# Expert routing moved from a stage of its own into the image loop

### Which function is being tuned?

```
h = tok(x)                                   # three Haar levels, gated bands
h = h + splat_attn(layernorm(h))
f = layernorm(h)
x4 = f + attn(layernorm(f) * g1 + b1) @ Wo   # 16 heads of 16
m = layernorm(x4) * g2 + b2                  # 4096 rows of 256
wts, idx = top_k(softmax(m @ Wg), 2); wts /= sum(wts)
ye[e] = gelu(m @ W1[e] + b1e[e]) @ W2[e] + b2e[e]     # 256 -> 1024 -> 256
out = h + x4 + sum over the two experts of wts * ye
```

### What was edited?

Routing is done per image, two rounds behind attention: POOL finds the two best experts of each row (`choose_experts`), PE ranks the rows within each expert by two small products and keeps running counts, ACT takes one exponential, and POOL computes each row's slot (`place_tokens`) and scatters the row, with token number, expert and weights appended, to its expert's region in DRAM. `h2` is stored straight into the output, and `x4` is added to it by an accumulating DMA that POOL issues. Behind the loop only the tile table is built. The expert stage loads a tile with one plain DMA; a partly filled last tile of an expert is shifted back, and its repeated rows are skipped by index. The output rows are gathered, the weighted expert result is added, and they are scattered back, each tile after the tile before. The combining stage is gone.

```diff
-    m_dram = dram("m_rows", [T, 2 * D], F16)
-    y_dram = dram("y_rows", [2 * T + NSLOT, D], F32)
+    slots = dram("slot_rows", [E * REGION, ROW // 2], I32)
+    out_rows = out.rearrange("i s d -> (i s) d")
...
     def store_h2(i):
...
+            sp.dma_start(img(out_rows)[i], h2).then_inc(h2_stored.sem, 16)
...
+        def load_tokens(j):
+            row = sp.value_load(trow[0:1, bass.ds(j, 1)], min_val=0, max_val=E * REGION - TT)
...
+            sp.dma_start(xg_i, slots[bass.ds(row, TT)].rearrange("(t p) d -> p t d", p=P)).then_inc(x_in.sem, 16)
...
+        def add_residual(i):
+            x4_ready.wait(pool, i, 1)
+            h2_stored.wait(pool, i, 1, alone=passed_pool)
+            pool.dma_start(img(out_rows)[i], x4, accum_op=ALU.add).then_inc(x4_added.sem, 16)
+
+        def choose_experts(i):
+            logit_read.wait(pool, i, 1)
...
+            pairs = [P, NS, E, E]
+            link(g.tensor_tensor(above[:], lg[:].unsqueeze(2).broadcast_to(pairs), lg[:].unsqueeze(3).broadcast_to(pairs), ALU.subtract), alone=passed_pool)
+            g.tensor_scalar(tied[:], above[:], 0.0, None, ALU.is_equal)
+            link(g.tensor_scalar(above[:], above[:], 0.0, None, ALU.is_gt))
+            link(g.tensor_tensor(tied[:], tied[:], lower[:].unsqueeze(1).broadcast_to(pairs), ALU.mult))
+            link(g.tensor_tensor(above[:], above[:], tied[:], ALU.add))
...
+            g.tensor_tensor(gap2[:], picked[:, 1, :, 2], picked[:, 0, :, 2], ALU.subtract).then_inc(chosen_ready.sem, 1)
...
+        def place_tokens(i):
+            ranks = ebase[:].unsqueeze(1).broadcast_to([P, NS, E])
+            gate_exp.wait(pool, i, 1)
+            rank_read.wait(pool, i, 1)
...
+            link(g.tensor_copy(pos_u[:], posf[:]), alone=passed_pool)
+            for t in range(NS):
+                for k in range(2):
+                    g.indirect_dma_start(slots, bass.IndirectOffsetOnAxis(ap=pos_u[:, k, t:t + 1], axis=0), mhl_i[:, t, :], None).then_inc(slots_written.sem, 16)
...
             if b_:
                 weights(i, 1, w1hi, w1lo)
+            if m_:
+                choose_experts(i - 2)
+            if b_:
                 weights(i, 2, w2hi, w2lo)
+            if m_:
+                place_tokens(i - 2)
             if a_:
                 inv_std(i + 1, 1)
                 inv_std(i + 1, 2)
             if c_:
-                expert_inputs(i - 1)
+                add_residual(i - 1)
+                expert_inputs(i - 1, first=not m_)
...
+        def add_rows(j, first=False):
+            idx_ready.wait(pool, j, 1)
+            if not first:
+                y_out.wait(pool, j - 1, 2, alone=passed_pool)
+            g.tensor_copy(sidx, idx_all[:, bass.ds(j * 2, 2)]).then_inc(sidx_ready.sem, 1)
+            sidx_ready.wait(pool, j, 1, alone=passed_pool)
             for t in range(2):
+                g.indirect_dma_start(og[:, t, :], None, out_rows, bass.IndirectOffsetOnAxis(ap=sidx[:, t:t + 1], axis=0),
+                                     bounds_check=T - 1, oob_is_err=False).then_inc(og_in.sem, 16)
+            y_ready.wait(pool, j, 1, alone=passed_pool)
             for t in range(2):
+                g.indirect_dma_start(out_rows, bass.IndirectOffsetOnAxis(ap=sidx[:, t:t + 1], axis=0), ys[:, t, :], None,
+                                     bounds_check=T - 1, oob_is_err=False).then_inc(y_out.sem, 16)
...
         def rows_out(j, e):
+            og_in.wait(dve, j, 2)
             down_done.wait(dve, j, 1)
-            y_free.wait_before(dve, j, 1)
             for t in range(2):
                 last = v.scalar_tensor_tensor(ys[:, t, :], acc[:, 2 * t, :], 1.0 / WS, b2e[:, bass.ds(e * D, D)], ALU.mult, ALU.add)
+            y_half.sig(last)
+            y_half.wait(dve, j, 1)
+            for t in range(2):
+                last = v.scalar_tensor_tensor(ys[:, t, :], ys[:, t, :], w_all[:, bass.ds(j * 2 + t, 1)], og[:, t, :], ALU.mult, ALU.add)
             y_ready.sig(last)
...
+        def router_ranks(i):
+            chosen_ready.wait(pe, i, 1)
+            t_.matmul(px[:, 256:256 + 2 * E], tri16[:], chosen[:].rearrange("p t e -> p (t e)"), start=True, stop=False)
+            rank_psum.sig(t_.matmul(px[:, 256:256 + 2 * E], ones16[:], before[:].rearrange("p t e -> p (t e)"), start=False, stop=True))
```

More of the change, by code:

```diff
@@ L39 @@
 NCOL = NSLOT // P
+ROW = 2 * D + 8
+SKIP = 1 << 20
+REGION = T + TT
 EPS = 1e-5
@@ L234, in build @@
     cT = sb("cT", [P, NC, K])
-    lall = sb("lall", [P, 2 * B, E])
+    te = lambda name, dt=F32: sb(name, [P, NS, E], dt)
+    lg, place, rk = (te(n) for n in ("lg", "place", "rk"))
+    above, tied, lower = sb("above", [P, NS, E, E]), sb("tied", [P, NS, E, E]), sb("lower", [P, E, E])
+    picked = sb("picked", [P, 3, NS, E])
+    masks = sb("masks", [P, 2, NS, E])
+    chosen, before = te("chosen", F16), te("before", F16)
+    ie, ebase = sb("ie", [P, E]), sb("ebase", [P, E])
+    gap2, e2, den, gate1 = (sb(n, [P, NS]) for n in ("gap2", "e2", "den", "gate1"))
+    one2, minus1, tokf = (sb(n, [P, NS]) for n in ("one2", "minus1", "tokf"))
+    posf, pos_u = sb("posf", [P, 2, NS]), sb("pos_u", [P, 2, NS], U32)
+    toki = sb("toki", [P, NS], I32)
     at[0] = 0
@@ L242, in build @@
     rt = lambda n: wk(n)
[L243 to L251, removed]
+    count, ntile, tbase, tend = (rt(E) for _ in range(4))
     cmp = rt(E * 16)
-    tcmp = rt(NT * E)
-    tef = rt(NT)
+    sq = rt(E * E)
+    tcmp, thot = rt(NT * E), rt(NT * E)
+    tef, trow_f, tbase_t, tcount_t, tnom, tskip = (rt(NT) for _ in range(6))
     iota_i = rt(P).bitcast(I32)
     iota_f = rt(P)
[L257 to L274, removed]
+    jstep, jtile = rt(16), rt(NT)
+    pos_i, pos_f = rt(2).bitcast(I32), rt(2)
+    inv_f = rt(NCOL)
     assert at[0] <= at_x4
     at[0] = E * D + E * FC + P // 2
-    xg = v3(wk(512).bitcast(F16), 2)
+    xg_w = wk(ROW)
+    xg = v3(xg_w.bitcast(F16), 2)
+    xmeta = v3(xg_w, 2)[:, :, D:D + 4]
+    xg_i = v3(xg_w.bitcast(I32), 2)
+    xtok = xg_i[:, :, D]
     xT_hi = v3(wk(256).bitcast(F16), 2)
@@ L283, in build @@
     ys = v3(wk(512), 2)
[L285 to L291, removed]
+    og = v3(wk(512), 2)
+    tex, trow = wk(NT).bitcast(I32)[0:1, :], wk(NT).bitcast(I32)[0:1, :]
+    inv, idx_all, w_all = wk(NCOL).bitcast(I32), wk(NCOL).bitcast(U32), wk(NCOL)
+    tef_all = wk(NT)
+    sidx, wsel = wk(2).bitcast(U32), wk(2)
+    assert at[0] <= at_x4
     img = lambda d: d.rearrange("(i t p) d -> i p t d", t=NS, p=P)
@@ L316, in build, with cnt @@
     C = {}
-    def cnt(name, per=1, unit=1):
-        C[name] = Count(sem(name), per, unit)
+    def cnt(name, per=1, unit=1, opened=True):
+        C[name] = Count(sem(name), per, unit, opened)
         return C[name]
@@ L436, in _ @@
             sp.dma_start(dst, a[name].partition_broadcast(P)).then_inc(dwt_w_ld, 16)
+        sp.wait_ge(mhl_zero, 1)
+        for e in range(E):
+            sp.dma_start(slots[e * REGION:e * REGION + TT].rearrange("(t p) d -> p t d", p=P), mhl_i).then_inc(pads_written, 16)
         with sp.Fori(0, NG - 1) as g:
@@ L475, in _ @@
         store_h2(0)
-        run_images_late(sp, image_round)
-        for c in (*c_in, y_free, res_in):
-            c.open(sp)
+        run_images(sp, image_round)
         sp.wait_ge(img_done_pe, 1)
@@ L485, in _ @@
                      allow_slow_non_contiguous=True).then_inc(r_ld, 16)
-        for c in (h2_stored, x4_stored, mhl_stored):
-            c.wait(sp, B - 1, 1)
         sp.wait_ge(route_done, 1)
[L489 to L530, removed]
+        slots_written.wait(sp, B - 1, 4)
+        def load_tokens(j):
+            row = sp.value_load(trow[0:1, bass.ds(j, 1)], min_val=0, max_val=E * REGION - TT)
+            xT_psum.wait_before(sp, j, 1, alone=passed_sp)
+            x_taken.wait_before(sp, j, 1, alone=passed_sp)
+            sp.dma_start(xg_i, slots[bass.ds(row, TT)].rearrange("(t p) d -> p t d", p=P)).then_inc(x_in.sem, 16)
+        with sp.Fori(0, NT) as j:
+            load_tokens(j)
     @block.gpsimd
@@ new lines, in place_tokens @@
+        def place_tokens(i):
+            ranks = ebase[:].unsqueeze(1).broadcast_to([P, NS, E])
+            gate_exp.wait(pool, i, 1)
+            rank_read.wait(pool, i, 1)
+            pool_p.start(pool, i)
+            link = pool_p.link
+            g.tensor_tensor(before[:, 0, :], before[:, 1, :], chosen[:, 1, :], ALU.add)
+            g.tensor_tensor(den[:], e2[:], one2[:], ALU.add)
+            g.tensor_scalar(tokf[:], tokf[:], float(S), None, ALU.add)
+            link(g.tensor_tensor(rk[:], rk[:], ranks, ALU.add))
+            g.tensor_tensor(gate1[:], den[:], minus1[:], ALU.pow)
+            g.tensor_copy(meta_i, tokf[:])
+            link(g.tensor_tensor(masks[:], masks[:], rk[:].unsqueeze(1).broadcast_to([P, 2, NS, E]), ALU.mult))
+            g.tensor_tensor(meta[:, :, 3], e2[:], gate1[:], ALU.mult)
+            link(g.tensor_tensor(masks[:, :, :, 0:4], masks[:, :, :, 0:4], masks[:, :, :, 4:8], ALU.add))
```

(145 more changed lines are left out.)

255 lines of the change are left out of this document (116 added, 139 removed).

### What does the profiler show before the change?

The page is one execution under the profiler, slowest core; times in us unless marked ns, Lnnn a source line. Parts: engine busy times, 40 slices in busy tenths (PEclk is TensorE's granted clock), DMA queues, the critical chain, the costliest instruction groups (busy, mean ns, idle before and its releaser), DMA issues.

```text
span 1323.7 us, 27807 instructions
## 1 busy us (share of the span) xinstructions
PE 978.7 (74%) x8438; PEld 734.3 (55%) x8439; DVE 882.1 (67%) x1728; ACT 428.9 (32%) x830; POOL 557.9 (42%) x545
## 2 busy tenths in 40 slices
PE   0001488888888888888888732699999999999940
PEld 0000255555554555555445522589999999999930
DVE  5999768887887888878887658244444444444427
ACT  0100034444544444444444411233333333333300
POOL 6111133555353345544534423255555555555420
PEclk9999689999998999999999965799999999999975
DMA  8111111121111111111111030122222222221129
GB/s 214 63 63 40 61 52 35 46 64 63 63 48 55 63 49 38 63 63 56 55 55 55 32 57 0 40 72 72 71 71 71 70 73 72 67 76 56 40 92 313
DMA packets 70472, 89.74 MB, mean 68 GB/s; under 512 B 15888, under 2 KB 61360, under 8 KB 69296
## 3 DMA queue, kind: packets, MB, share of 16 engines
q1 hardware_dynamic: 62048, 67.13, 16.2%
q0 software_dynamic: 8400, 22.32, 5.5%
HBM read 58.23 MB, written 31.20 MB: 68 GB/s over the span
## 4 chain that ended last, share of the span: by engine, by line
PE 56%; DVE 18%; issue 14%; ACT 6%; DMA 3%; SPq 1%; POOL 1%; DVEq 0%; ACTq 0%; POOLq 0%
PE big L1668 16%; PE acc L1678 16%; DVE work L1090 5%; PE big L1484 5%; ACT work L778 4%; PE big L1449 3%; PE acc L1474 3%; PE big L1450 2%; PE big L1466 2%; DVE work L1085 2%; DMA work<-y_rows 1%; DMA expert_w<-in_L_tok_bd 1%; DVE work L1046 1%; PE px L1402 1%; ACT work L744 1%
## 5 line engine op out<-in xcount | busy, mean ns | idle before, releaser
L1668 PE MATMUL big<-work,expert_w 128*128 128x256 f16 x1872 | 214.8, 276 | 3.0 <-ACT work L842 3.0
L1678 PE MATMUL acc<-expert_w,work 128*128 x1872 | 212.2, 274 | 4.9 <-DVE work L1318 4.9
L849 ACT ACTIVATE work<-big,work 128x256 f32<-128x256 f32 x312 | 122.3, 476 | 276.0 <-DVE work L1318 234.9
L1668 PEld LDWEIGHTS big<-work,expert_w 128*128 x1872 | 185.0, 99 | 26.6 <-issue 3.4
L1678 PEld LDWEIGHTS acc<-expert_w,work 128*128 128x128 f16 x1872 | 182.5, 98 | 26.0 <-issue 5.2
L1329 DVE SCALAR_TENSOR_TENSOR work<-acc,work 128x256 f32<-128x256 f32 x78 | 29.5, 419 | 191.7 <-PE acc L1678 191.7
L1090 DVE TENSOR_REDUCE work<-big 128x4 f32<-128x1024 f32 x128 | 149.1, 1217 | 5.1 <-PE big L1466 5.0
L1466 PE MATMUL big<-work 64*128 64x256 f16 x1024 | 98.9, 284 | 51.5 <-DVE work L1085 18.2
L585 POOL TENSOR_TENSOR work<-work,halfneg 128x2 f32<-128x2 f32 x48 | 35.2, 734 | 240.1 <-DVE work L1021 240.1
L778 ACT ACTIVATE work<-big 128x1024 f32<-128x1024 f32 x128 | 122.9, 1024 | 24.8 <-PE big L1466 24.3
L664 POOL DMA_INDIRECT y_rows<-work,sidx x78 | 98.2, 1259 | 47.1 <-POOL sidx L661 33.5
(11 more groups left out here) (263 smaller groups left out, 1715.2 us busy)
## 6 DMA issues: line engine op xcount, KB each, us to landing
work<-in_L_ffn_W SPq DMA_DIRECT2D x32, 512.0 KB, 4.0
work<-y_rows SPq DMA_DIRECT2D x32, 256.0 KB, 4.3
expert_w<-in_x SPq DMA_DIRECT2D x4, 1024.0 KB, 5.2
rec_rows<-expert_w SPq DMA_DIRECT2D x4, 1024.0 KB, 4.0
work<-rec_rows SPq DMA_DIRECT2D x16, 256.0 KB, 2.7
h_rows<-work SPq DMA_DIRECT2D x16, 256.0 KB, 2.2
x_rows<-work SPq DMA_DIRECT2D x16, 256.0 KB, 2.2
m_rows<-work SPq DMA_DIRECT2D x16, 256.0 KB, 2.2
```

The source lines that it names most:

```text
L849: last = s.activation(hf[:, f, :], big[:, half, k * TT:(k + 1) * TT], ACT.Gelu_apprx_tanh, bias=b1e[:, bass.ds(e * FC + f, 1)], scale=1.0 ...
L1668: last = t_.matmul(dst, w[:, bass.ds(e * (NC * F) + (c * F + f * P), P)], x[:, c, :], start=(n == 0 and c == 0), stop=(n == 2 and c == NC ...
L1678: last = t_.matmul(acc[:, 2 * t, :], x[:, f, t * P:(t + 1) * P], w[:, bass.ds(e * (FC * D) + f * D, D)], start=(f == 0 and n == 0), stop=( ...
```

### How long did it take before?

| | us |
|---|---|
| median of 3 runs | 1323.08 (1322.29 to 1328.83) |
| profiled execution | 1325.4, its span 1323.7 |
| PE busy | 978.7 (74% of the span) |
| DVE busy | 882.1 (67%) |
| POOL busy | 557.9 (42%) |
| ACT busy | 428.9 (32%) |

### Faster or slower?

Slower: a run takes 8.0% more time than it did.

The changed kernel takes 1430.32 us in the median of 4 runs (1426.89 to 1433.39), against 1323.98 us before: a ratio of 1.080, 95% interval 1.076 to 1.084, so 106 us slower. The prediction was 1388 us, range 1310 to 1450, slower with 0.75. The profiled execution took 1431.16 us, its span 1429.5 us.

The account below looks back on a forecast made before the run. The prediction took the image loop as DVE-paced, with DVE waiting for a late POOL, and the expert tiles as paced by a DRAM loop. Terms +95, +30, -40 and -20 us gave 1388 us, range 1310 to 1450.

Parts of the forecast that it names:

- The loop of scatter, landing, gather, landing and add takes about 11.7 us, so the expert stage gains 30 us.: Expert stage, 39 tiles: one loop of transfers and add takes about 11.7 us a tile instead of 10.9, +30 us.
- The forecast's terms: Expert tile loop: two issues each way at about 1.25 and 1.0 us, landings about 2 and 3, DVE 1.9.
- POOL reaches the second inverse deviation 7.5 us late, and 13 rounds gain 95 us.: Image loop: routing on POOL delays its answer from 608.1 to near 615.5 us; DVE waits 7.5 us in 13 rounds, +95.
- The last images' placing stands in the open, so the routing saves only 20 us.: Behind the image loop: routing shrinks from much of 52 us, but the last images' placing is exposed, -20 us.
- The combining stage leaves a last scatter, 40 us saved.: After the expert tiles: the 46 us combining stage with PE idle goes, a last scatter remains, -40 us.
- the removals: Combining stage gone (-40 us) and shorter routing behind the loop (-20); if only these counted, near 1265 us.

### Why the time came out inside the range, and which steps were wrong

The direction was right: 1430.32 us measured, 1388 predicted. The main cause of the 106 us is the expert stage, 98 us longer, and most of that is a closed loop through DRAM: each tile's rows are read from the output, added to, and written back before the next tile's rows may be read. That the total came inside the range is in part luck: the expert stage was put 68 us too low and the image loop 24 us too high.

- *The loop of scatter, landing, gather, landing and add takes about 11.7 us, so the expert stage gains 30 us.* The mechanism was right, its size was not: 13.5 us a tile against 10.9 before, so 98 us. With the gather read from rows that nobody writes, but the wait kept, a tile took 13.6 us; with the wait gone as well, 12.1 us; with the gather issued a tile ahead into a second buffer, 11.6 us, and the kernel 1359.73 us. So about 73 of the 98 us belong to the loop. The other 25 were left in that last run: PE waited 17.5 us more than before for DVE, whose two added operations come in front of the split that the next matmuls need, and PE was busy 7.9 us longer. The forecast's terms add up to 11.4 us. What they missed is 2.6 us of gaps, 0.92 us between the add and the first scatter, 1.10 between the landing and the first gather, and 0.30 inside each pair; and the two scatters took 1.84 and 1.54 us in place of 1.25 each. The landings were shorter, 1.7 and 1.9 us instead of 2 and 3.
- *POOL reaches the second inverse deviation 7.5 us late, and 13 rounds gain 95 us.* The loop's part was 71 us, and DVE waited 3.7 us a round and not 7.5. Nor is that wait all of the reason: with the four scatters of a round replaced by plain stores from SyncE it was gone, and a round fell only from 41.8 to 40.8 us (37.8 before). A second path of nearly the same length stood behind it, which the forecast put at nothing. The choosing of experts pushes POOL's second weight split to where DVE does the next image's affinities, short operations that PE waits for. In the changed kernel one of them, on two elements, took 1.33 to 1.66 us in each of the eleven rounds instead of 0.17, and PE waited 17.5 us for the affinities, where its matmuls had not waited for them before.
- That split was then moved and left out, both on top of the plain stores. Held back until the affinities were done, it stretched a later DVE operation from 0.19 to 2.13 us, PE idled for 2.45 us, in the stretch behind the same matmul took 0.42 us instead of 0.27, and the total did not move (1406.15 us against 1406.18). With the split left out, rounds took 36.7 us at a granted clock of 0.98, against 40.8 at 0.91. So the split in its new place costs these rounds their 4.1 us. I estimate that 2.6 of them go through the clock, for with the plain stores rounds at 1.00 took 38.2 us and those at 0.85 to 0.92 took 38.8 to 43.6. PE's wait alone does not decide whether the clock falls, for it stood in all of these rounds; what does is open. Leaving the split out also takes 5 us of POOL's work and a load out of the round; the kernel before did that work in 37.8 us a round, so what the change adds beside the scatters is about 3 us a round. No run leaves the split out and keeps the scatters, so the two parts of a round's 3.9 us are not separated: at a clock of 1.00 a round took 40.4 us in the changed kernel and 38.2 with the plain stores.
- The Trainium skill, page "SBUF — State Buffer", section "Who interferes with whom", says that VectorE and GpSimd share one port pair as an exclusive lock, and that a VectorE instruction with two SBUF inputs contends with a GpSimd instruction that reads SBUF. The trace agrees: the operation of 2.13 us has two SBUF inputs, began 0.04 us after POOL's and ended 0.05 us after it. The operation on two elements has one tensor input, so this sentence does not cover it; that it waited for POOL too is read from the times alone, for with the plain stores it ended 0.03 us after POOL's operation. The Trainium skill says there too that a reduction never contends on trn2; the trace agrees, for the maxima beside POOL's split kept their 1.2 us.
- *The last images' placing stands in the open, so the routing saves only 20 us.* The saving behind the loop was 26.5 us. The last image's choosing and placing did stand in the open, 16.9 of the 31.0 us that are left there; and the drain of the loop grew by 19.1 us, for which the prediction had no term of its own.
- *The combining stage leaves a last scatter, 40 us saved.* It was 37.1 us.

So the removals, 64 us together, were sized well; what replaced them cost 169 us. The kernel with both costs fully treated was not built; with the plain stores and the gather's wait gone together it took 1346.24 us, still above 1323.98. No run shows a place for the weight split in which it collides with nothing, nor the two-buffer gather together with it.

### What carries over to other kernels?

Accumulating rows in DRAM tile by tile makes a loop of two issues and two landings; add it up with the gaps of the trace and compare it with a tile before removing a combining stage, or let the reads run ahead. In the runs here the reads that ran ahead were of rows that nobody writes; a row of the output that neighbouring tiles of two experts share would be read before the first of them had written it, so that way out was not shown for the sum itself. Work put on an engine that has idle time also moves what that engine does next: look at which short operations of other engines run at the new moment, whether they stretch, and whether TensorE waits for them. And a removed wait that brings little points to a second path of nearly the same length.

### What did the runs show that I had not expected?

- An indirect transfer on POOL started 0.87 to 0.93 us after the operation that it waited for, and 0.30 to 0.31 us after another one; in the changed kernel its issue took 0.96 to 1.84 us, the longest directly behind DVE's add.
- With the plain stores, rounds of the image loop took 38.2 us at a granted clock of 1.00 (three of eleven) and mostly about 42 at 0.85 to 0.90, with the same program. In the changed kernel one round took 42.0 us at 0.99, so there the clock is not the only cause.
- The kernel before had the collision already, in a milder form. In six of its eleven rounds the split stretched a DVE operation on 128x32 elements to between 1.69 and 2.08 us, and these are the rounds of 38.6 to 40.9 us; the other five took 36.2 to 36.6. Two of its rounds, and that operation in the second:

```profile
538.08:574.63 36.55, 31.43 (x264) 20.00 (x260) 30.02 (x63) 16.70 (x28) 17.27 (x15) 0.98 0.18 57
574.63:613.25 38.62, 32.50 (x281) 20.58 (x276) 31.64 (x63) 16.94 (x29) 17.31 (x15) 0.98 0.17 54
...
595.26 1.70 DVE L1046 TENSOR_TENSOR work<-work 128x32 f32<-128x32 f32 x1
```

- The 32 small POOL operations of choosing and placing, some 10 us, fitted into a round of 36.7 us, from which only the scatters' issues and the second weight split with its load had been left out.
